# Audio tower on 8 cores: first stage of batch 0 in two parts, one operation per first variance, new orders and banks

## What was changed

Batch 0's scores, maxima, differences, exponential, transposes and block copies are done for tile 0 alone and then for tiles 1 and 2 together, and tile 0 uses a score bank and a transpose bank of its own; ScalarE makes all block copies, where VectorE made those of batch 0. x_tok gets one more column, of sqrt(eps), so that segment_values also gives sqrt(eps) times the sum, and the variance is made in one scalar_tensor_tensor (that column squared, plus the variance) in place of sum_squares and an addition. All banks are assigned anew. The orders of all engines change. Copies of coef_t, the last values, one q_ch and the second mix go from VectorE to ScalarE, k_tok of batch 1 from ScalarE to VectorE; some of the tree's steps change between VectorE and GpSimd. The first store of batch 0 waits for VectorE's copies of its tiles 0 and 1. keep_warm blocks change in place and number.

```diff
...
@@ -40,6 +40,8 @@
...
+    XT = D + 2
+    ALL_TILES, FIRST_TILE, OTHER_TILES = slice(0, NT), slice(0, 1), slice(1, NT)
     PARTS = (slice(0, NT - 1), slice(NT - 1, NT))
...
-        S_BANK = (1, 2)
-        SEG_PT_BANK = (7, 7)
-        H_BANKS = ((3, 6, 0), (5, 7, 1))
-        ROUTER_BANK, WP_ROUTER_BANK = 1, 2
-        YT_BANKS = ((1, 4, 3), (3, 5, 6))
-        K_BANKS = ((0, 7), (0, 6))
-        K_TOK_BANKS = ((5, 5), (0, 5))
-        QV_BANKS = ((6, 2, 4), (3, 1, 2))
-        KV_BANK = (3, 1)
-        MIX_BANK = (3, 6)
-        Q_CH_BANKS = ((4, 7), (2, 4))
-        OUT_BANKS = ((7, 3, 5), (2, 7, 3))
-        COEF_BANKS = ((7, 3), (7, 3))
-        FFN_BANKS = ((1, 6, 2), (4, 5, 0))
-
...
+        MIX_BANK = (1, 4)
+        Q_CH_BANKS = ((6, 0), (7, 1))
+        OUT_BANKS = ((3, 6, 5), (2, 5, 7))
+        COEF_BANKS = ((4, 4), (0, 1))
+        FFN_BANKS = ((1, 5, 6), (2, 3, 7))
+        FIRST_S_BANK, FIRST_SEG_PT_BANK = 1, 6
+
+        def s_ps(b, t):
+            return bank(FIRST_S_BANK if b == t == 0 else S_BANK[b])[:, 0:NT * SEGTOK].rearrange("p (t k) -> p t k", k=SEGTOK)
+
+        def seg_pt_ps(b, t):
+            return bank(FIRST_SEG_PT_BANK if b == t == 0 else SEG_PT_BANK[b])[0:SEGTOK, 0:NT * P].rearrange("p (t q) -> p t q", q=P)
 
         def h_ps(b, t):
...
+            sp.wait_ge(result_done_vector, 2)
+            sp.dma_start(out[:, 0, 0:NT - 1, :], result[0][:, 0:NT - 1, :]).then_inc(stored, 16)
             sp.wait_ge(result_done, 1)
-            sp.dma_start(out[:, 0, 0:NT - 1, :], result[0][:, 0:NT - 1, :]).then_inc(stored, 16)
+            sp.dma_start(out[:, 0, NT - 1, :], result[0][:, NT - 1, :]).then_inc(stored, 16)
             sp.wait_ge(result_done, 2)
-            sp.dma_start(out[:, 0, NT - 1, :], result[0][:, NT - 1, :]).then_inc(stored, 16)
             sp.wait_ge(result_done_vector, 3)
...
                     nc.gpsimd.memset(x_tok[b][:, :, D:D + 1], 1.0)
+                    nc.gpsimd.memset(x_tok[b][:, :, D + 1:D + 2], EPS ** 0.5)
                     nc.gpsimd.memset(paths[b][:, :, LEAVES - 1], STEPS_AT_END)
-                nc.gpsimd.memset(minus_half[:, :], -0.5)
+                nc.gpsimd.memset(minus_half[:, :], -0.5).then_inc(ones_built, 1)
...
+                nc.gpsimd.tensor_copy(paths[b][:, :, 20:30], paths[b][:, :, 9:19]).then_inc(later_done_gpsimd, 1)
             nc.gpsimd.dma_start(w_in[:, :], w_in_leaf).then_inc(w_in_loaded, 16)
             fill_mask()
+            pool.wait_ge(mask_filled, 1)
+            cut_mask_below()
             clear_identity()
-            build_ones()
             pool.wait_ge(ident_cleared, 1)
             build_identity()
+            build_ones()
+            cut_mask_above()
             pool.wait_ge(var1_done, 1)
             first_deviations(0, 0)
             pool.wait_ge(var1_done, 2)
             first_deviations(0, 1)
             pool.wait_ge(var1_done, 3)
             first_deviations(0, 2)
-            cut_mask_below()
-            pool.wait_ge(mask_cut, 1)
-            cut_mask_above()
             pool.wait_ge(rest_high_done, 1)
...
-            exponentials(0)
+            exponentials(0, FIRST_TILE)
+            act.wait_ge(seg_pt_done, 1)
+            blocks(0, FIRST_TILE)
+            act.wait_ge(s_shifted, 2)
+            exponentials(0, OTHER_TILES)
+            act.wait_ge(seg_pt_done, 2)
+            blocks(0, OTHER_TILES)
+            act.wait_ge(s_shifted, 3)
+            exponentials(1, ALL_TILES)
+            act.wait_ge(w_a_loaded, 16)
+            round_first_weights(QV_COLUMNS)
             act.wait_ge(router_transposed, 1)
             copy_router()
-            act.wait_ge(s_shifted, 2)
-            exponentials(1)
-            act.wait_ge(w_a_loaded, 16)
-            round_first_weights(QV_COLUMNS)
-            act.wait_ge(w_b_loaded, 16)
-            act.wait_ge(rest_loaded, 16)
-            round_rest(K_COLUMNS)
-            act.wait_ge(seg_pt_done, 2)
-            blocks(1)
-            round_rest(QV_COLUMNS)
-            act.wait_ge(seg_rz_done, 1)
+            act.wait_ge(seg_pt_done, 3)
+            blocks(1, ALL_TILES)
+            act.wait_ge(y_done, 1)
             tokens(0, 0)
             act.wait_ge(yt_done, 1)
             round_first(0, 0)
             round_second(0, 0)
-            act.wait_ge(seg_rz_done, 2)
-            tokens(0, 1)
-            act.wait_ge(yt_done, 2)
-            round_first(0, 1)
-            round_second(0, 1)
+            act.wait_ge(w_b_loaded, 16)
+            act.wait_ge(rest_loaded, 16)
+            round_rest(QV_COLUMNS)
             act.wait_ge(wp_router_done, 1)
             act.wait_ge(wp_t_loaded, 16)
             copy_projected_router()
+            act.wait_ge(yt_done, 2)
+            round_second(0, 1)
+            round_first(0, 1)
+            round_second_weights(QV_COLUMNS)
             act.wait_ge(yt_done, 3)
             round_first(0, 2)
+            repeat_second_weights(QV_COLUMNS)
             round_second(0, 2)
-            repeat_second_weights(QV_COLUMNS)
-            round_second_weights(QV_COLUMNS)
+            tokens(0, 1)
+            round_rest(K_COLUMNS)
+            round_first_weights(K_COLUMNS)
+            act.wait_ge(seg_rz_done, 3)
+            tokens(0, 2)
             repeat_second_weights(K_COLUMNS)
-            round_first_weights(K_COLUMNS)
             round_second_weights(K_COLUMNS)
-            act.wait_ge(y_done, 4)
+            act.wait_ge(seg_rz_done, 4)
...
             queries_by_channel(1, 1)
+            act.wait_ge(mix_done, 4)
+            mix_heads(1)
             act.wait_ge(rstd2_done, 1)
             gelus(0, 0)
             gelus(0, 1)
             act.wait_ge(rstd2_done, 2)
             gelus(0, 2)
+            act.wait_ge(coef_t_done, 1)
+            coefficients(0, 0)
             act.wait_ge(rstd2_done, 3)
             gelus(1, 0)
             gelus(1, 1)
+            act.wait_ge(coef_t_done, 2)
+            coefficients(0, 1)
             act.wait_ge(rstd2_done, 4)
             gelus(1, 2)
             act.wait_ge(coef_t_done, 3)
             coefficients(1, 0)
-            finish_tile(0, 1)
-            act.wait_ge(ffn_done, 3)
+            act.wait_ge(coef_t_done, 4)
+            coefficients(1, 1)
             finish_tile(0, 2)
+            act.wait_ge(ffn_done, 4)
+            finish_tile(1, 0)
 
         @block.vector
...
+                nc.vector.tensor_tensor(seg_p[b][:, tiles, :], s_ps(b, tiles.start)[:, tiles, :], s_max[b][:, tiles].unsqueeze(2).to_broadcast([P, tiles.stop - tiles.start, SEGTOK]),
                                         ALU.subtract).then_inc(s_shifted, 1)
-            def blocks(b):
-                for s in range(2):
-                    last = nc.vector.tensor_copy(seg_pt[b][half(s), :, half(s)], seg_pt_ps(b)[:, :, half(s)])
-                last.then_inc(seg_pt_copied_vector, 1)
             def segment_sums(b, t):
                 nc.vector.reciprocal(seg_rz[b][:, t:t + 1], h_ps(b, t)[:, D:D + 1]).then_inc(seg_rz_done, 1)
             def first_statistics(b, t):
                 nc.vector.bn_stats(stats1[b][:, t, :], h_ps(b, t)[:, 0:D]).then_inc(stats1_done, 1)
             def first_moments(b, t):
                 nc.vector.bn_aggr(moments1[b][:, t, :], stats1[b][:, t, :]).then_inc(moments1_done, 1)
-            def sum_squares(b, t):
-                nc.vector.tensor_scalar(seg_zz[b][:, t:t + 1], h_ps(b, t)[:, D:D + 1], h_ps(b, t)[:, D:D + 1], EPS, ALU.mult, ALU.mult).then_inc(seg_zz_done, 1)
             def first_variances(b, t):
-                nc.vector.tensor_scalar(var1[b][:, t:t + 1], moments1[b][:, t, 1:2], seg_zz[b][:, t:t + 1], None, ALU.add).then_inc(var1_done, 1)
+                root = h_ps(b, t)[:, D + 1:D + 2]
+                nc.vector.scalar_tensor_tensor(var1[b][:, t:t + 1], root, root, moments1[b][:, t, 1:2], ALU.mult, ALU.add).then_inc(var1_done, 1)
...
             clear_warm()
+            fill_ones(1)
             clear_blocks(0)
             clear_blocks(1)
+            query_ones(0)
+            clear_rest()
+            fill_ones(0)
+            dve.wait_ge(s_done, 1)
+            score_maxima(0, FIRST_TILE)
             mark_rows()
-            fill_ones(1)
-            clear_rest()
-            dve.wait_ge(s_done, 3)
-            score_maxima(0)
             dve.wait_ge(s_max_done, 1)
-            shift_scores(0)
+            shift_scores(0, FIRST_TILE)
             dve.wait_ge(w_in_loaded, 16)
             sum_router()
-            dve.wait_ge(w_in_summed, 1)
+            dve.wait_ge(s_done, 3)
+            score_maxima(0, OTHER_TILES)
+            dve.wait_ge(s_max_done, 2)
+            shift_scores(0, OTHER_TILES)
             average_router()
             dve.wait_ge(w_in_averaged, 1)
             centre_router()
-            dve.wait_ge(seg_pt_done, 1)
-            blocks(0)
             dve.wait_ge(s_done, 6)
-            score_maxima(1)
-            dve.wait_ge(s_max_done, 2)
-            shift_scores(1)
```

(227 more changed lines are left out.)

299 lines of the change are left out of this document (140 added, 159 removed).

## The program it belongs to

```python
def reference(x, Wq, bq, Wk, bk, Wv, bv, Wp, bp, W_in, W_out):
    xs = x.reshape(B, -1, 128, 192)[:, :, ::2, :]          # padded to segments of 128
    scores = einsum('bnqd,bnkd->bnqk', xs, xs) / sqrt(192)  # 64 x 64 in each segment
    h = einsum('bnqk,bnkd->bnqd', softmax(scores), xs).reshape(B, -1, 192)
    y = layernorm(h)
    q, k, v = [(y @ W.T + b) as 12 heads of 16 for W, b in (Wq, bq), (Wk, bk), (Wv, bv)]
    q, k = softmax(q, over the 16 channels), softmax(k, over the tokens)
    kv = einsum('bhnd,bhne->bhde', k, v) / sqrt(16)
    h = h + einsum('bhnd,bhde->bhne', q, kv) @ Wp.T + bp
    z = layernorm(h)
    logits = z @ W_in.T                                     # 21 nodes of a binary tree
    # each token walks down the tree by the signs of its logits
    return h + (gelu of the logit at each node of its path) @ W_out
```

## Baseline

| what | value |
|---|---|
| time, median of 2 runs | 49.39 us (48.83 to 49.96) |
| profiled execution's own time | 48.6 us |
| its span on the slowest core | 47.0 us (all cores 46.6 to 47.0) |
| TensorE products busy | 40.4 us (86%) |
| VectorE busy | 35.8 us (76%) |
| ScalarE busy | 25.1 us (53%) |
| GpSimd busy | 13.7 us (29%) |
| chain that ended last, by engine | PE 58%, DMA 13%, DVE 13%, issue 7% |

### One profiled run, no edit

How to read it: one execution, slowest core, us unless ns; L and a number is a source line. 1 busy time by engine, 2 the same in 40 slices (tenths; PEclk the granted TensorE clock), 3 DMA queues, 4 the chain that set the end, 5 groups by cost and what they waited for, 6 DMA issues and landing times.

```text
span 47.0 us, 1100 instructions; the slowest of 8 cores (46.6 to 47.0 us)
## 1 busy us (share of the span) xinstructions
PE 40.4 (86%) x267; PEld 30.7 (65%) x267; DVE 35.8 (76%) x151; ACT 25.1 (53%) x69; POOL 13.7 (29%) x38
## 2 busy tenths in 40 slices
PE   0499970989997999999999999999999999799700
PEld 0225520668555878679889999999896997455200
DVE  0963056089979999999999999898998999852710
ACT  0900003016879899699979699978152212526000
POOL 1660000000478929040000280005002869720000
PEclk9999999999999999999999999999999999999995
DMA  0199299999600000000000000000000000000453
GB/s 0 24 229 62 60 234 298 226 208 247 145 26 7 0 14 0 0 0 7 0 0 0 0 0 0 0 0 14 0 0 7 0 0 0 7 0 0 183 197 122
DMA packets 2442, 2.73 MB, mean 58 GB/s; under 512 B 242, under 2 KB 2050, under 8 KB 2436
## 3 DMA queue, kind: packets, MB, share of 16 engines
q1 hardware_dynamic: 2404, 2.64, 23.0%
q0 software_dynamic: 32, 0.02, 1.7%
HBM read 2.07 MB, written 0.59 MB: 57 GB/s over the span
## 4 chain that ended last, share of the span: by engine, by line
PE 58%; DMA 13%; DVE 13%; issue 7%; SPq 2%; DVEq 0%
DMA x_ch<-x_ch_dram 13%; PE psum L1009 10%; PE psum L984 9%; PE psum L989 8%; PE psum L980 5%; PE psum L1018 5%; PE psum L998 4%; PE psum L1001 3%; PE psum L1004 3%; PE psum L993 2%; DVE y L618 2%; PE psum L973 2%; DVE result L690 1%; PE psum L1012 1%; PE psum L968 1%
## 5 line engine op out<-in xcount | busy, mean ns | idle before, releaser
L1023 PE MATMUL psum<-warm 128*128 128x512 bf16 (+2 forms) x21 | 6.5, 422 | 1.8 <-DVE warm L577 1.8
L343 POOL TENSOR_TENSOR rstd<-var,minus_half 128x1 f32<-128x1 f32 x6 | 3.5, 585 | 11.8 <-DVE var L616 11.8
L1009 PE MATMUL psum<-mix,q_ch 97*128 97x224 f32 (+1 forms) x24 | 5.2, 358 | 0.1
L346 POOL TENSOR_TENSOR q_norm<-q_exp,q_rsum 128x288 f32<-128x288 f32 x3 | 2.0, 678 | 9.8 <-DVE q_rsum L642 9.8
L1009 PEld LDWEIGHTS psum<-mix,q_ch 97*128 97x128 f32 (+1 forms) x24 | 4.3, 189 | 0.4 <-issue 0.4
L1023 PEld LDWEIGHTS psum<-warm 128*128 128x128 bf16 x21 | 2.0, 109 | 3.7 <-issue 2.9
L461 ACT ACTIVATE gelu<-h,rstd 128x32 f32<-128x32 f32 x6 | 1.7, 316 | 4.6 <-POOL rstd L350 4.6
L984 PE MATMUL psum<-w_hi,yt 128*128 128x416 f32 x12 | 4.1, 379 | 0.0
L954 PEld LDWEIGHTS psum<-x_ch 96*64 96x64 f32 x48 | 2.1, 150 | 2.9 <-issue 2.9
L954 PE MATMUL psum<-x_ch 96*64 96x64 f32 x48 | 2.6, 247 | 1.4 <-DMA x_ch<-x_ch_dram 1.4
L432 ACT ACTIVATE seg_p<-seg_p 128x192 f32<-128x192 f32 x2 | 0.7, 362 | 5.4 <-DVE seg_p L601 5.4
(11 more groups left out here) (120 smaller groups left out, 109.7 us busy)
## 6 DMA issues: line engine op xcount, KB each, us to landing
x_tok<-x_tok_dram SPq DMA_DIRECT2D x2, 288.0 KB, 5.8
out<-result SPq DMA_DIRECT2D x2, 192.0 KB, 2.0
w_raw<-w_first_dram SPq DMA_DIRECT2D x1, 304.0 KB, 7.3
x_ch<-x_ch_dram SPq DMA_DIRECT2D x1, 288.0 KB, 6.1
x_ch<-x_ch_dram SPq DMA_DIRECT2D x1, 192.0 KB, 2.6
out<-result SPq DMA_DIRECT2D x2, 96.0 KB, 1.8
wp_ext<-wp_t_dram SPq DMA_DIRECT2D x1, 168.0 KB, 5.1
rest_raw<-w_second_dram SPq DMA_DIRECT2D x1, 152.0 KB, 7.4
```

Of the source, the lines that this page charges most:

```text
L343: nc.gpsimd.tensor_tensor(rstd1[b][:, t:t + 1], var1[b][:, t:t + 1], minus_half[:, t:t + 1], ALU.pow).then_inc(rstd1_done, 1)
L1009: last = nc.tensor.matmul(out_ps(b, t), q_ch[b][0:k, g, t * P:(t + 1) * P], mix[b][0:k, g, :], start=(g == 0), stop=(g == 1))
L1023: nc.tensor.matmul(bank(free_bank)[:, 0:n * P].rearrange("p (r c) -> p r c", c=P), still, still.unsqueeze(1).to_broadcast([P, n, P]), star ...
```

## Measured

The edit saved 3.6% of the run time.

| | before | changed |
|---|---|---|
| median of all runs | 48.82 us (10 runs) | 48.99 us (11 runs) |
| lowest run | 48.6 us | 46.66 us |
| ratio of the runs without a late core | 1 | 0.9638 (95%: 0.9594 to 0.9682) |
| spans of the profiled execution | 46.6 to 47.0 us | 43.8 to 45.3 us, one core 47.2 us |

The change makes the kernel 3.6% faster, about 47.1 us (46.66 to 47.25) beside 48.8.

A forecast was written before the change was run, and what follows sets the result against it. TensorE hardly rests from about 16 to 38 us; the chain ahead and VectorE's work behind set start and end. +0.1 - 0.4 = -0.3 us, 0.2 us more off the measured median: 48.9 us, 8 in 10 between 48.0 and 50.0.

The forecast's parts named there:

- Front: Ahead of the first projection: VectorE's new order holds some 6.1 us, projection at 15.9 instead of 16.08 us, 0.2 us earlier.
- Middle: From first projection to keys: waits turn 0.5 us of gain at the projection into about 0.1 us of loss.
- ScalarE's last weight rounding: Ahead of the keys: estimated at 20.2 us from old durations in the new order; the keys wait for it.
- Tail: Behind 38.5 us: three coefficient copies off VectorE, earlier second deviations and earlier stores save 0.4 us; the last chain stays.
- Earlier second deviations and earlier stores: Behind 38.5 us: named beside the coefficient copies as shortening the end, within the 0.4 us together.
- The way to a slower time: Dense part: ScalarE late, each late bank holds TensorE 0.3 to 0.5 us, three times; about 50.2 us; over 2% slower 0.20.

## Afterwards

### Why the time was forecast too high

**The measured outcome and its main cause.** The changed kernel takes 0.9638 (0.9594 to 0.9682) of the time before, about 1.8 us less, because VectorE has less to do in the two places where TensorE waits for it, ahead of the projections and behind the attention, and because batch 0's first tile no longer waits for its other two. With the split first stage, the one-operation variances and the coefficient copies on ScalarE all put back as they were, nearly all of the gain was gone (0.9939, 0.9903 to 0.9975). Each alone, by the stretches of the traces: variances in two operations again, 0.88 us up to the keys (47.61 us in one execution, beside 47.06 us); coefficient copies on VectorE again, 0.60 us in the tail; the first stage in one piece again, 0.59 us to the first projection (47.23 us in one execution). The variances and the first stage overlap: put back together they cost 1.22 us up to the keys. What batch 0's block copies on ScalarE give by themselves was not tried.

**The number.** The forecast of 48.9 us lies beside the median of all executions, 48.99 us, by luck: in seven of twelve executions one core or more ended 2 to 4.5 us behind the others, which was not foreseen and makes that median, and without such a core the kernel took 46.66 to 47.25 us, below the range of 48.0 to 50.0 us. Of the 1.8 us between 48.9 and 47.06 us, 0.4 us is the time before, taken as 49.39 less 0.2 us where ten runs have 48.82 us; the rest is in the steps that follow.

**Front: the direction was right, the size was off.** The prediction had the first projection 0.2 us earlier, from the lengths of VectorE's operations in their new order, added up to 6.1 us from the second maximum to the end of the low part of tile 0. The stretch took 5.34 us (9.85 to 15.19 us), while its records' lengths do add up to 6.15 us. The step that failed is that addition: a record's length holds an end that the next operation overlaps (0.37 us long, the next one 0.29 us later). The Trainium skill, in "VectorE: DVE Perf Modes", section "The DRAIN you can't avoid", says that an operation waits for the pipeline to empty but that one which is not held starts earlier; this trace agrees with the second half, by that 0.29 us. The same sum on the kernel before comes out too long as well, 7.54 us for a stretch of 6.29 us; the forecast set its sum against a measured start, and so all of its excess was taken from the gain. Counted from the start of the second batch's scores, the projection came at 7.07 instead of 7.92 us, 0.85 us earlier.

**Middle: a loss was forecast, a gain came.** The prediction let ScalarE's last weight rounding, at 20.2 us by added lengths, hold the keys, and so turned the front's gain into a loss of 0.1 us. It ended at 18.94 us, 1.3 us sooner, and the keys began at 19.24 us without a wait for it in the profile. ScalarE's records overlap too (8.57 us of lengths from 11.07 to 18.94 us, a stretch of 7.87 us), which accounts for 0.7 us of that; the rest stays open. From the first projection to the keys it took 3.88 instead of 4.22 us. Of these 0.34 us, 0.25 us came with the one-operation variances, as the variances put back in two operations took them away again: the second projection waits for VectorE's low part of tile 1 (0.28 us, and 0.41 us with them put back). The other 0.08 us came with the new orders, as they stay when both the variances and the first stage are put back (4.14 us). This step is the largest miss: at the start of the keys about 0.1 us of loss was forecast, and counted from the scores 1.19 us of gain measured. It cancelled a gain that in truth went through to the end: the 18 us from keys to the end of the attention were the same, 17.95 and 17.90 us.

**Tail: the move named was the right one, 0.4 us was a little too small.** The move of the coefficient copies off VectorE was named. From the end of the attention to the last result the trace shows 6.57 us before on four cores and 6.03 us changed, 0.54 us less, and 0.96 to 1.02 us less on the other four, whose clock had fallen most. With the copies alone put back on VectorE the stretch was 0.60 us longer, so the whole gain of the tail was gone, though not place by place: 0.39 us of it came ahead of the last weighting of the leaves, where the kernel before was hardly slower (3.85 beside 3.80 us), and 0.21 us behind it, where the change had gained 0.49 us. How much the new orders add there is open. Earlier second deviations and earlier stores, which the forecast named too, were not tried.

**The way to a slower time did not come.** ScalarE, with more copies, was feared to hold banks in the dense part. It is busier there (9.62 instead of 8.98 us of the ten from 15 us on), and yet the keys came earlier and the stretch to the attention's end did not grow.

**The sum.** Expected were +0.1 - 0.4 = -0.3 us within the kernel. Measured were -0.85 (front), -0.34 (middle), -0.05 (to the attention's end), -0.05 and -0.49 (tail), together -1.78 us.

### What to carry to other kernels

Where an engine's operations follow each other without a wait, add their starts, not their recorded lengths, and put the same sum to the kernel before, so that its error cancels. In front of a dense stretch of one engine, count the small operations of the engine that it waits for: one operation of 0.2 us fewer per tile was worth more here than the early start of a tile (0.88 beside 0.59 us), and in the trace the sum up to the last result grew by as much (0.87 us) when it was put back. A wait that rests on such a sum alone, as here for ScalarE's last rounding, should not cancel a gain ahead of it.

### What the runs showed of the hardware

TensorE's first products can stay slow for longer on single cores. In the changed kernel the first products end at 3.06 us and the first scores start at 3.17 us on core 2 and, behind their load, at 3.49 us on core 6; before, the products reached up to the scores (3.46 and 3.40 us). Core 3 and core 6 of the changed kernel, the same scores and the same blocks of zeros:

```profile
3.16 0.70 PE L957 MATMUL psum<-x_ch 96*64 96x64 f32 x8
...
7.13 0.70 PE L957 MATMUL psum<-x_ch 96*64 96x64 f32 x16 [0.25 <-DMA x_ch<-x_ch_dram]
```

```profile
3.49 0.70 PE L957 MATMUL psum<-x_ch 96*64 96x64 f32 x8 [0.43 <-DMA x_ch<-x_ch_dram]
...
7.16 0.95 PE L1026 MATMUL psum<-warm 128*128 128x512 bf16 x2
8.04 1.18 PE L957 MATMUL psum<-x_ch 96*64 96x64 f32 x16
```

On core 3 sixteen score products take the 0.70 us that eight took in the beginning; on core 6 they take 1.18 us, and core 6 reaches its first projection 9.06 us behind them instead of 7.07. Yet the granted clock is 1.00, its level of 2.4 GHz, in all stretches of both cores from 0 to 12 us: that row does not show this state, the products' lengths do. With 18 instead of 14 blocks of zeros in the first keep_warm, which fill the gap, a late core was in one of four executions instead of seven of twelve; over all kernels run it was three of 14 executions with the gap filled and 20 of 28 with the gap open. That the gap is the cause is likely, not shown. The Trainium skill, "TensorE: Matmul & The Clock Gate", section "What's actually happening", says that the array stands throttled until activity releases it, and that the point of release varies with where in a free-running observation the first product lands; the longer products and their change from core to core fit that, the row of the granted clock does not.

In the tail the granted clock falls on some cores and not on others. In the three us before, from 39 to 42 us, TensorE was busy for 2.74 us on core 4 and 2.75 us on core 2, both at 1.00. The next windows of cores 4 and 2 of the kernel before (the clock is the first number after POOL's):

```profile
42.00:45.00 3.00, 2.29 (x10) 1.18 (x9) 1.32 (x5) 0.81 (x3) 0.00 (x0) 0.71 0.28 102
```

```profile
42.00:45.00 3.00, 2.36 (x12) 1.11 (x11) 1.76 (x7) 0.81 (x3) 0.00 (x0) 1.00 0.27 98
```

0.71 is a stretch partly at 1.2 GHz, and there the last part of the kernel takes 3.14 instead of 2.72 us. In the changed kernel no core shows such a lengthening; three cores did with the coefficient copies back on VectorE (2.86 to 2.92 instead of 2.44 us). Which core it meets, the traces don't explain.
